# A transformer layer with routed experts: expert sums split between ScalarE and VectorE, first queries rotated by VectorE, and token transposes moved behind the bursts

## What was changed

Five things change. The sum of the expert results: ScalarE scales the gathered rows by the gate weights in place, eight activations of 128x128 for a sequence, and VectorE adds them in two additions of 128x512 instead of eight fused multiply-adds of 128x128. The first queries are rotated and split by VectorE, in a buffer of their own. The table of reciprocal row sums (`rb_s`) is made by GpSimd instead of VectorE. The staged transposes of the normalized input lie in another buffer, which is first overwritten by attention at the second quarter of the first unit instead of the first. The bursts begin 4 tiles later, the gathers 7 tiles later and 9 instead of 10 tiles apart, and the transposes of a token group stand six tiles behind the start of a burst instead of inside it.

```diff
-FFN_AT, FFN_STEP = 3 * NK + 8, 12
-XC_AT, XC_STEP = 12 * NK + 10, 10
+FFN_AT, FFN_STEP = 3 * NK + 12, 12
+XC_AT, XC_STEP = 12 * NK + 17, 9
...
             if head == "fT":
-                if (n + BS) % 4 == 0 and (n + BS) // 4 < NQ:
-                    its.append((what, f"fT{(n + BS) // 4}"))
+                continue
...
-        if p - 4 in bursts and BS * bursts[p - 4] % 4 == 4 - BS and (BS * bursts[p - 4]) // 4 + 2 < NQ:
-            its.append(("FX", (BS * bursts[p - 4]) // 4 + 2))
+        if p - 6 in bursts and bursts[p - 6] + 1 < NQ:
+            both(f"fT{bursts[p - 6] + 1}")
+            if bursts[p - 6] + 2 < NQ:
+                its.append(("FX", bursts[p - 6] + 2))
...
-            its.append(("XC", (p - 9 - XC_AT) // XC_STEP))
+            its.extend([("XS", (p - 9 - XC_AT) // XC_STEP), ("XC", (p - 9 - XC_AT) // XC_STEP)])
...
-        flat = PT[1][:, :, :, :].rearrange("p g k q -> p (g k q)")
-        stage = [flat[:, 512 * i:512 * i + 512] for i in range(B)]
+        flat = PT[0][:, :, :, :].rearrange("p g k q -> p (g k q)")
+        rot_k0, q0_a, q0_b = cn_s[1], bandT[:, 0, :], bandT[:, 1, :]
+        stage = [None] + [flat[:, 512 * i:512 * i + 512] for i in range(6)] + [bandT[:, 0, :]]
...
         @block.gpsimd
-                    if head in ("ks", "qs"):
+                    if head == "ks" or head == "qs" and n:
                         rotate(n, 0 if head == "ks" else 1)
+                elif x_[0] == "RS":
+                    u = x_[1]
+                    pool.wait_ge(nchain, 2 * u + 2)
+                    after(pool, cx_free, u)
+                    nc.gpsimd.tensor_tensor(rb_s[:, :, :], rinvT[:, :].unsqueeze(1).broadcast_to([128, J, C]),
+                                            pick_s[:, :].unsqueeze(2).broadcast_to([128, J, C]), ALU.mult).then_inc(rs_ready, 1)
...
         @block.scalar
+                elif x_[0] == "XS":
+                    b = x_[1]
+                    act.wait_ge(gat_in, 128 * (b + 1))
+                    for k in range(2):
+                        for t in range(NI):
+                            last = nc.scalar.activation(gat[k][:, t, :], gat[k][:, t, :], ACT.Copy, scale=pw[:, k, NI * b + t:NI * b + t + 1])
+                        last.then_inc(scaled, 1)
...
         @block.vector
+                    if name == "qs0":
+                        TT, part = nc.vector.tensor_tensor, part_s[1]
+                        TT(rot_[:, :], q0_a, q0_b, ALU.add).then_inc(qchain, 1)
+                        TT(part[:, 0, :], q0_a, q0_b, ALU.add).then_inc(qchain, 1)
+                        dve.wait_ge(qchain, 2)
+                        TT(q0_a, rot_[:, :], part[:, 0, :], ALU.subtract).then_inc(qchain, 1)
+                        TT(part[:, 1, :], rot_[:, :], part[:, 0, :], ALU.subtract).then_inc(qchain, 1)
+                        dve.wait_ge(qchain, 4)
+                        TT(part[:, 2, :], q0_a, part[:, 1, :], ALU.subtract).then_inc(parts_ready[1], 1)
...
-                    if u == 0 and Q == (1 if ORDER[0] == 0 else 3):
+                    if u == 0 and Q == 2:
                         dve.wait_ge(gate_filled, B)
                         for c in range(1, B):
                             dve.wait_ge(xnT_out[c], 16)
...
             def row_sums(u):
                 dve.wait_ge(s_exped, NK * (u + 1))
+                after(dve, rs_ready, u)
...
-                dve.wait_ge(nchain, 2 * u + 2)
-                after(dve, cx_free, u)
-                nc.vector.tensor_tensor(rb_s[:, :, :], rinvT[:, :].unsqueeze(1).broadcast_to([128, J, C]),
-                                        pick_s[:, :].unsqueeze(2).broadcast_to([128, J, C]), ALU.mult).then_inc(rs_ready, 1)
...
-                    dve.wait_ge(gat_in, 128 * (b + 1))
                     for k in range(2):
-                        for t in range(NI):
-                            if k:
-                                dve.wait_ge(zchain, 8 * b + 1 + t)
-                            nc.vector.scalar_tensor_tensor(z_[:, t, :], gat[k][:, t, :], pw[:, k, NI * b + t:NI * b + t + 1], z_[:, t, :],
-                                                           ALU.mult, ALU.add).then_inc(zchain, 1)
+                        dve.wait_ge(scaled, 2 * b + k + 1)
+                        if k:
+                            dve.wait_ge(zchain, 2 * b + 1)
+                        nc.vector.tensor_tensor(z_, gat[k], z_, ALU.add).then_inc(zchain, 1)
```

More of the change, by code:

```diff
@@ L97, in burst @@
             if head == "fT":
-                if (n + BS) % 4 == 0 and (n + BS) // 4 < NQ:
-                    its.append((what, f"fT{(n + BS) // 4}"))
-            elif i < BS and n + i < NBLK:
+                continue
+            if i < BS and n + i < NBLK:
                 its.append((what, f"{head}{n + i}"))
@@ L242, in layer_kernel @@
         rot_a, rot_b = (sb(n, [128, L]) for n in ("rot_a", "rot_b"))
-        rot = sb("rot", [128, L])
+        rot_ = sb("rot", [128, L])
         rest = rot_a
@@ L317, in layer_kernel @@
         xgT_ready, gelu_done, y_ready = sem("xgT_ready"), sem("gelu_done"), sem("y_ready")
-        rot_terms, rot_ready, pchain = sem("rot_terms"), sem("rot_ready"), sem("pchain")
+        rot_terms, rot_ready, pchain, qchain = sem("rot_terms"), sem("rot_ready"), sem("pchain"), sem("qchain")
         parts_ready, parts_out = [sem(f"{n}_parts_ready") for n in "kq"], [sem(f"{n}_parts_out") for n in "kq"]
@@ L324, in layer_kernel @@
         near_out, band_in, bandT_ready, rv_done = [sem(f"near_out{i}") for i in range(2)], sem("band_in"), sem("bandT_ready"), sem("rv_done")
-        nchain, rs_ready, rb_ready, cx_free = sem("nchain"), sem("rs_ready"), sem("rb_ready"), sem("cx_free")
+        scaled, nchain, rs_ready, rb_ready, cx_free = sem("scaled"), sem("nchain"), sem("rs_ready"), sem("rb_ready"), sem("cx_free")
         xb_in, gat_in, z_ready, zchain, out_done = sem("xb_in"), sem("gat_in"), sem("z_ready"), sem("zchain"), sem("out_done")
@@ L503, in _ @@
                     b = x_[1]
-                    sp.wait_ge(zchain, 8 * (b + 1))
+                    sp.wait_ge(zchain, 2 * (b + 1))
                     sp.dma_start(out_v[b], zb[b % 3]).then_inc(out_done, 16)
@@ L520, in rotate @@
                 n = 2 * b + i
+                m = n - (n > 1)
+                rot = rot_k0 if n == 0 else rot_
                 pool.wait_ge(rot_terms, n + 1)
@@ L527, in rotate @@
                 nc.gpsimd.tensor_tensor(part[:, 0, :], rot_a[:, :], rot_b[:, :], ALU.add).then_inc(rot_ready, 1)
-                pool.wait_ge(pchain, 3 * n + 1)
-                pool.wait_ge(rot_ready, n + 1)
+                pool.wait_ge(pchain, 3 * m + 1)
+                pool.wait_ge(rot_ready, m + 1)
                 nc.gpsimd.tensor_tensor(rest[:, :], rot[:, :], part[:, 0, :], ALU.subtract).then_inc(pchain, 1)
                 nc.gpsimd.tensor_tensor(part[:, 1, :], rot[:, :], part[:, 0, :], ALU.subtract).then_inc(pchain, 1)
-                pool.wait_ge(pchain, 3 * n + 3)
+                pool.wait_ge(pchain, 3 * m + 3)
                 nc.gpsimd.tensor_tensor(part[:, 2, :], rest[:, :], part[:, 1, :], ALU.subtract).then_inc(parts_ready[i], 1)
@@ L576, in _ @@
                         for k in range(2):
-                            after(pool, zchain, 8 * (b - 1) + 4 * k + t + 1)
+                            after(pool, zchain, 2 * (b - 1) + k + 1)
                             nc.gpsimd.indirect_dma_start(out=gat[k][:, t, :], out_offset=None, in_=y_d,
@@ L688, in rotary @@
                     dve.wait_ge(consts, 16 * len(loads))
-                if head in ("k", "q"):
+                if head in ("k", "q") and name != "q0":
                     after(dve, parts_ready[1 - i], b + i)
                 dst, tab = (rot_b, sin_s) if head[1:] else (rot_a, cos_s)
-                nc.vector.scalar_tensor_tensor(dst[:, :], bank(name)[:, :], float(DH) ** -0.5 if i else 1.0, tab[:, :],
+                if head[0] == "q" and b == 0:
+                    dst = q0_b if head[1:] else q0_a
+                nc.vector.scalar_tensor_tensor(dst if dst is q0_a or dst is q0_b else dst[:, :], bank(name)[:, :], float(DH) ** -0.5 if i else 1.0, tab[:, :],
                                                ALU.mult, ALU.mult).then_inc(drained(name), 1)
@@ L869, in _ @@
                         if n == B - 1:
-                            dve.wait_ge(zchain, 8 * B)
+                            dve.wait_ge(zchain, 2 * B)
                         nc.vector.tensor_tensor(xb[:, :, :], bank(name)[:, :].rearrange("p (t d) -> p t d", t=NI), xb[:, :, :], ALU.add).then_inc(z_ready, 1)
@@ L919, in fill @@
                     pe.wait_ge(rel_ready, 2)
-                    pe.wait_ge(pchain, 3 * (2 * (n // NI) + 1) + 1)
+                    if n < NI:
+                        pe.wait_ge(qchain, 1)
+                    else:
+                        pe.wait_ge(pchain, 3 * (2 * (n // NI)) + 1)
                 elif head == "fT":
@@ L945, in fill @@
                         for a in range(A):
```

(2 more changed lines are left out.)

## The computation

```python
x = L0_attn_x                                     # (8, 512, 128)
xn = _layernorm(x, axis=-1)
x = x + _L0_attn_ref(xn, w_q, w_k, w_v, w_o, rel_emb) + _L0_ffn_ref(xn, Wg, W1, b1, W2, b2)

# attention
q, k = rotary(q), rotary(k); q = q / sqrt(8)
scores = q @ k.T + einsum('bhqd,qkd->bhqk', q, rel)      # causal, then softmax
ctx = attn @ v + einsum('bhqk,qkd->bhqd', attn, rel)
out = ctx @ w_o.T

# experts: the two largest of 8 gate probabilities, normalized
h = gelu(x @ W1[e] + b1[e]); y_e = h @ W2[e] + b2[e]
y = sum over the token's two experts of P_norm[e] * y_e
```

## Where the time went without the edit

| | before |
|---|---|
| time, median of 3 runs | 950.82 us (949.9 to 954.74) |
| the profiled execution, time | 953.79 us |
| its span | 952.0 us |
| TensorE matmuls busy | 672.5 us (71%) |
| VectorE busy | 523.7 us (55%) |
| ScalarE busy | 444.4 us (47%) |
| GpSimd busy | 325.3 us (34%) |
| mean granted TensorE clock | 0.835 of full speed |

### One profiled run, no edit

How to read it: one execution, slowest core, us unless ns; L and a number is a source line. 1 busy time by engine, 2 the same in 40 slices (tenths; PEclk the granted TensorE clock), 3 DMA queues, 4 the chain that set the end, 5 groups by cost and what they waited for, 6 DMA issues and landing times. The chain is left out here.

```text
span 952.0 us, 25574 instructions
## 1 busy us (share of the span) xinstructions
PE 672.5 (71%) x10380; PEld 467.6 (49%) x10380; DVE 523.7 (55%) x1199; ACT 444.4 (47%) x1410; POOL 325.3 (34%) x311
## 2 busy tenths in 40 slices
PE   3474744586657888788887889788888865656664
PEld 2451521243445567665665567655666453334342
DVE  2728624393245563656565562656566746564663
ACT  1211422253236656666666566666567533332432
POOL 2702647347311342214311252214311463443330
PEclk9755756698679999999999999999999986666767
DMA  8691228145378573886769575876759565846422
GB/s 256 228 311 28 63 70 198 59 111 143 103 222 170 137 179 100 231 165 155 161 174 204 124 164 129 225 164 152 169 161 193 120 147 163 173 98 157 101 68 56
DMA packets 206533, 143.62 MB, mean 151 GB/s; under 512 B 142992, under 2 KB 181008, under 8 KB 204112
## 3 DMA queue, kind: packets, MB, share of 16 engines
q1 hardware_dynamic: 194336, 103.62, 45.5%
q0 software_dynamic: 9776, 31.81, 12.3%
q10 hardware_dynamic: 2304, 6.55, 2.1%
HBM read 90.82 MB, written 53.28 MB: 151 GB/s over the span
## 5 line engine op out<-in xcount | busy, mean ns | idle before, releaser
L652 ACT ACTIVATE P<-S,nmax 128x288 f32<-128x288 f32 (+15 forms) x512 | 246.2, 486 | 364.6 <-DVE nmax L783 217.0
L978 PE MATMUL S<-kst,qst 72*32 72x416 bf16 (+15 forms) x2048 | 153.6, 307 | 97.2 <-ACT P L652 78.3
L783 DVE TENSOR_REDUCE nmax<-S 128x1 f32<-128x416 f32 (+7 forms) x256 | 140.9, 550 | 140.6 <-remote 83.0
L986 PE MATMUL S<-bias_s,id_s 128*32 128x64 f32 (+1 forms) x3072 | 202.0, 327 | 22.1 <-issue 21.7
L804 DVE STREAM_TRANSPOSE PT<-P 128x512 f32<-128x512 f32 (+11 forms) x384 | 207.6, 541 | 8.7 <-DMA xnT_d<-PT 4.2
L1002 PE MATMUL CX<-PT,vz 128*32 128x128 f32 (+3 forms) x2560 | 122.5, 288 | 61.1 <-issue 60.3
L978 PEld LDWEIGHTS S<-kst,qst 72*32 72x32 bf16 x2048 | 64.2, 103 | 191.7 <-ACT P L652 145.0
L569 POOL DMA_INDIRECT ffn<-in_w1x,widx x71 | 67.6, 953 | 225.1 <-DVE ffn L863 215.9
L1002 PEld LDWEIGHTS CX<-PT,vz 128*32 128x32 f32 x2560 | 92.1, 125 | 90.5 <-issue 88.5
L986 PEld LDWEIGHTS S<-bias_s,id_s 128*32 128x32 f32 x3072 | 109.5, 119 | 44.1 <-issue 34.7
L786 DVE TENSOR_REDUCE nmax<-S 128x2 f32<-128x320 f32 (+7 forms) x128 | 56.1, 438 | 128.8 <-PE S L986 78.9
(11 more groups left out here) (122 smaller groups left out, 614.6 us busy)
## 6 DMA issues: line engine op xcount, KB each, us to landing
bias_s<-bias_d SPq DMA_DIRECT2D x64, 264.0 KB
near_d<-P SPq DMA_DIRECT2D x128, 128.0 KB
qst<-part_q SPq DMA_DIRECT2D x48, 192.0 KB
kst<-part_k SPq DMA_DIRECT2D x48, 192.0 KB
bias_d<-qr_s SPq DMA_DIRECT2D x16, 528.0 KB
band<-near_d SPq DMA_DIRECT2D x64, 128.0 KB
xg_d<-band ACTq DMA_DIRECT2D x9, 512.0 KB, 11.9
ffn<-xg_d SPq DMA_DIRECT2D x18, 256.0 KB
```

What stands on the lines that cost most here:

```text
L652: ins = nc.scalar.activation(P[Q % 2][:, base:base + n], S[s % NS][:, 256 * o:256 * o + n], ACT.Exp, bias=nmax[:, s % NS, g:g + 1], accum_ ...
L783: nc.vector.tensor_reduce(nmax[:, s % NS, gs_[0]:gs_[0] + 1], S[s % NS][:, 0:n], axis=AX.X, op=ALU.max, negate=True).then_inc(s_reduced, 1)
L978: mm(m[C * a:C * a + C, 256 * o:256 * o + n], qst[i][0:KS, 2 * a + g, C * j:C * j + C], kst[i][0:KS, 2 * a + g, 0:n], start=(o == 0), stop ...
L986: last = mm(dst, id_s[:, C * a:C * a + C], near, start=False, stop=True, skip_group_check=True)
```

## On the chip

The kernel now needs 2.1% more time.

The changed kernel takes 968.53 us (median of 10 runs) against 948.77 us before: a ratio of 1.0209, with a 95% interval of 1.0176 to 1.0241. It is 2.1% slower. The profiled execution of the changed kernel took 964.12 us, with a span of 962.1 us. All ratios compare executions in the faster of the two states that this program shows, so they can differ a little from the quotient of two medians.

What follows compares the result with a forecast made beforehand. No single engine was taken to bound the kernel; the loop of row maximum, exponential and transpose set the pace, VectorE slowest over long tiles. The sum -4 - 8 - 8 + 10 = -10 us gave 941 us, range 924 to 957.

Steps and rivals of the forecast that it cites:

- slower case: Scaling serializes fully, 3 us a batch or 24 us, later bursts yield half of 20 us: about 965 us; slower chance 0.14.
- The start: VectorE's first transpose no longer waits 4.24 us for stores sharing its buffer; 3.5 us of rotation partly paid back: 4 off.
- The table of reciprocal sums: Moving it to GpSimd spares VectorE 0.69 us in each of 16 units; of 11 us, 8 come off.
- The transposes outside the bursts: VectorE's 1.79 us wait before its copy leaves the burst's serial chain: half a microsecond for 17 bursts, 8 us off.
- The tail: VectorE stands still until ScalarE's eight scalings finish: about 1.2 us more a batch, 8 batches, 10 us back.

## Review

### Why the prediction was wrong

The prediction was a gain of 10 us (941 us, range 924 to 957), the sum of four terms: 4 us off at the start, 8 for the table on GpSimd, 8 for the transposes outside the bursts, and 10 us paid in the tail. The kernel lost 2.1%, 968.53 against 948.77 us.

**The main cause is a part of the change to which the sum gave no term: the bursts four tiles later.** Attention goes in units of 24 tiles of scores, and a burst is the experts' work on four blocks of tokens, put in every 12 tiles. With the bursts alone put back to their old tiles, the changed kernel came from 1.0209 to 1.0051 of the time before, about 15 us, and its stretch with bursts (tiles 96 to 288 of 384, one profile of each kernel) from 441.5 to 425.5 us. With the bursts alone moved later in the kernel before, it took 3.4% more, and the stretch 454.4 instead of 421.7 us. The prediction mentions later bursts only in its slower case, as gains that shrink, and never asks what the tiles from which a burst goes away had been waiting for behind it. Each burst at tile 20 of a unit covered the landing of a store: the second quarter's probabilities are stored after tile 15, and tile 20 writes into the same buffer. With a burst at tile 20 ScalarE never waited there; with bursts at tiles 12 and 0 it waited nine times, 21.8 us. When the last quarter was given columns of its own, with the bursts still late, the stretch fell by 11.7 us in the changed kernel and by 16.4 us in the kernel before with late bursts; the whole time hardly moved, as those columns bring a new wait at the first tile of a unit. So the bare store is about 12 of 16 us in the changed kernel. The remainder is open: 4.3 us there, and 16.3 us where the transposes are inside the bursts. That TensorE's largest product with the values now falls into the burst at tile 12 was tried as its cause: moved out of the burst, with the store's wait already removed, it brought 0.2 us. In the kernel before with late bursts and the other columns, TensorE's granted clock in the stretch was 0.93 of full speed against 0.97 before, but its busy time rose only from 349.9 to 356.4 us, so the clock does not account for all of the 16.3 us either.

**The start: 4 us off.** Right in kind and in size. VectorE's wait of 4.24 us for the staged transposes and its wait of 2.85 us before the normalization are both gone, and at tile 48 the changed kernel was 3.5 us ahead, with the bursts late or put back. At tile 72 it was 9.0 us ahead, and 3.9 us with the bursts put back; what made the 5 us between the two was not tested.

**The table of reciprocal sums: 8 us off.** Right where it acts, and lost again in the changed kernel. Two pairs of kernels differ, within the stretch, in little but the table: one with early bursts and the transposes outside them (434.8 to 425.5 us), one with late bursts and the transposes inside (454.4 to 453.4 us). In both, the step of tile 6 (the time from its row maximum to the next), from which the table was taken, got 0.7 to 0.8 us shorter in every one of the eight units, 5.9 us in all; what the rest of the unit made of it differed between the pairs, by more than the table itself. In the changed kernel the copy of the transposed tokens falls into the same tile 6, and its step took 2.8 us a unit against 2.7 us before: one edit filled the place that another had emptied. The prediction took the two terms as independent.

**The transposes outside the bursts: 8 us off.** This step failed too, by a cost that it put at nothing. Moved alone in the kernel before they cost 1.4% (interval 0.7 to 2.1), and the stretch took 13.1 us more. The bursts did get shorter by half a microsecond each, as forecast (8.2 us in 16 bursts), though not by the wait: VectorE's wait before the copies fell by 30.7 us and that before the additions of the experts' results rose by 35.0 us. The two tiles of a unit to which transposes and copy were moved took 20.6 us longer in the eight units of the stretch. The prediction said that copy and transposes remain outside the burst, and gave their new place no price. With the bursts late the same move gained a per cent (from 1.0308 to 1.0209), as the quarter that waits for the store then took 17.0 us less.

**The tail: 10 us paid.** The price of a batch was right, and the tail did not grow by it. ScalarE's eight scalings took 2.44 us for a batch, 0.31 us each rather than 0.36, and VectorE's own work was held 3.25 us a batch instead of 1.99 us, which is 10.1 us in eight batches. The forecast of 1.2 us a batch does not follow from its own figures (2.9 + 1.4 - 2.15 us is 2.15 us) without an overlap that it does not name; the trace has one, as the first addition runs beside the last four scalings. But the tail as a whole, tiles 288 to 383, took 194.0 against 190.8 us, with the end of the last burst in it, which was not there before, and 189.7 us with the bursts put back. No run took the scaling back alone, and the gathers were moved with it, so how the extra 10 us were absorbed was not shown.

The strongest way to be slower was named as a scaling that serializes at 3 us a batch, 965 us. The time came out near it, for another reason: that is luck.

### What to carry to other kernels

A block of other work in a pipeline also hides latencies of the stages around it. Before moving it, list what is reused soon after its old place (here a buffer whose store has to land) and count how much time stays between the store and the reuse without the block. A wait inside a block is only a gain if nothing later in the same block waits for the same chain: look at the sum of the waits of the whole block, not at one instruction's. And work that is moved out of a block has a price where it goes: an operation that stood beside a wait costs its whole time amid work without a pause, and two moves can meet in the same tile.

### What the hardware showed that was not expected

The store of the second quarter is two transfers of 128 KB. From the start of their issue at 569.93 us to ScalarE's restart at 578.35 us 8.4 us passed, with other transfers of SyncE issued just before and behind it. The Trainium skill, in "DMA: Bandwidth & Descriptors", section "Anatomy of one DMA — SWDGE (gpsimd) path", fits a transfer that GpSimd issues as about 2.0 us plus its bytes at 436 GB/s. An estimate from that page would be under 3 us for these two. They are issued by SyncE, and the trace shows about three times as much in this place; the measurement decides here. The profile gives the 16 DMA engines a busy share of 1.05 in these 8.4 us (a transfer counts whole where it starts), so queueing behind other transfers is likely; how much of the time it is was not measured.

The moves did not add up. The transposes outside the bursts cost 1.4% with the bursts at the old tiles and gained about 1.0% with the late ones, where they shortened the wait for the store from 35.5 to 21.8 us. Late bursts cost 3.4% with the transposes inside and, in the changed kernel, about 1.6%.
